# Graph attention on eight cores: other stage limits for the running maximum, and the x groups spread over more loads

**Profile.** How to read it: one execution, slowest core, us unless ns; L and a number is a source line. 1 busy time by engine, 2 the same in 40 slices (tenths; PEclk the granted TensorE clock), 3 DMA queues, 4 the chain that set the end, 5 groups by cost and what they waited for, 6 DMA issues and landing times.

```text
span 141.7 us, 2935 instructions; the slowest of 8 cores (140.3 to 141.8 us)
## 1 busy us (share of the span) xinstructions
PE 130.4 (92%) x1091; PEld 123.9 (87%) x1091; DVE 116.8 (82%) x304; ACT 42.8 (30%) x141; POOL 4.6 (3%) x13
## 2 busy tenths in 40 slices
PE   4978999999989899999999899999999999999930
PEld 2746899999989899999998899999999999999910
DVE  0599989899789699878888998778788797968983
ACT  3119500038800026870000026992000000164430
POOL 3001000000000000000000000000000000002121
PEclk9999999999999999999999999999999999999998
DMA  4899999999999999999999999999999999300111
GB/s 105 178 320 307 346 329 329 334 348 313 309 365 305 311 282 313 344 350 323 316 346 329 330 340 291 319 315 302 346 344 276 338 345 295 114 0 0 56 37 56
DMA packets 14637, 38.62 MB, mean 273 GB/s; under 512 B 1568, under 2 KB 4384, under 8 KB 14624
## 3 DMA queue, kind: packets, MB, share of 16 engines
q1 hardware_dynamic: 14624, 38.45, 85.1%
HBM read 37.91 MB, written 0.52 MB: 271 GB/s over the span
## 4 chain that ended last, share of the span: by engine, by line
DMA 39%; PE 38%; SPq 14%; DVE 5%; issue 1%; ACT 1%; DVEq 0%
DMA adj_sb<-adj_flat 39%; PE acc L308 36%; SPq L252 8%; SPq L239 5%; DVE wgt L633 2%; DVE work L702 1%; DVE stats L685 1%; DVE agg L677 1%; DVE work L712 0%; PE p_two L385 0%; ACT work L507 0%; ACT agg L513 0%; PE p_one L385 0%; PE acc L385 0%; SPq L262 0%
## 5 line engine op out<-in xcount | busy, mean ns | idle before, releaser
L308 PE MATMUL acc<-x_sb,wgt 128*128 128x129 f32 x896 | 103.7, 276 | 1.9 <-DVE wgt L633 1.8
L308 PEld LDWEIGHTS acc<-x_sb,wgt 128*128 128x128 f32 x896 | 101.4, 192 | 3.7 <-DVE wgt L633 3.2
L633 DVE SCALAR_TENSOR_TENSOR wgt<-p_one,g_cols,adj_sb 128x1024 f32<-128x1024 f32 (+2 forms) x48 | 47.1, 1014 | 8.4 <-DMA adj_sb<-adj_flat 7.3
L633 DVE SCALAR_TENSOR_TENSOR wgt<-p_two,g_cols,adj_sb 128x1024 f32<-128x1024 f32 (+1 forms) x29 | 35.9, 1245 | 5.1 <-DMA adj_sb<-adj_flat 4.7
L485 ACT ACTIVATE x_sb<-x_sb,q_cols 128x128 f32<-128x128 f32 x56 | 17.2, 420 | 0.1
L308 PEld LDWEIGHTS acc<-own_scaled,wgt 128*128 128x128 f32 x128 | 14.7, 192 | 1.5 <-POOL own_scaled L809 0.9
L308 PE MATMUL acc<-own_scaled,wgt 128*128 128x129 f32 x128 | 15.4, 279 | 0.6 <-ACT x_sb L465 0.5
L581 DVE CUSTOM_DVE_ANT_0 junk<-x_sb,work 128x128 f32<-128x128 f32 x64 | 14.6, 287 | 0.9 <-DMA x_sb<-x_flat 0.8
L451 ACT ACTIVATE g_cols<-gap 128x12 f32<-128x12 f32 (+2 forms) x4 | 0.8, 212 | 43.5 <-DVE gap L602 43.5
L492 ACT COPY sums<-acc 128x258 f32<-128x258 f32 (+2 forms) x4 | 1.5, 375 | 29.4 <-PE acc L308 29.4
L296 PE MATMUL acc<-zeros 128*128 128x387 bf16 x21 | 6.2, 437 | 1.9 <-POOL zeros L805 1.9
(11 more groups left out here) (68 smaller groups left out, 46.0 us busy)
## 6 DMA issues: line engine op xcount, KB each, us to landing
adj_sb<-adj_flat SPq DMA_DIRECT2D x52, 512.0 KB, 17.5
x_sb<-x_flat SPq DMA_DIRECT2D x16, 258.0 KB, 16.8
adj_sb<-adj_flat SPq DMA_DIRECT2D x12, 320.0 KB, 15.5
adj_sb<-adj_flat SPq DMA_DIRECT2D x12, 192.0 KB, 11.1
out<-work SPq DMA_DIRECT2D x2, 128.0 KB, 1.9
out<-work SPq DMA_DIRECT2D x1, 192.0 KB, 2.1
aw_sb<-a_and_w SPq DMA_DIRECT2D x1, 65.0 KB, 1.9
wgb_sb<-w_t_and_rows SPq DMA_DIRECT2D x1, 65.0 KB, 5.8
```

The source lines that it names most:

```text
L308: return nc.tensor.matmul(acc_of(b), wgt[:, t % SLOTS, b * P:(b + 1) * P], table_of(t), start=False, stop=t == NT - 1, skip_group_check=True)
L633: return nc.vector.scalar_tensor_tensor(out=wgt[:, t % SLOTS, part], in0=(p_two, p_one)[s % 2][:, part], scalar=g_cols[:, t:t + 1], in1=ad ...
```

**Timings so far.**

- time, median of 3 runs: 143.66 us (143.22 to 144.31)
- the profiled execution: 144.54 us, its slowest core's span 141.8 us
- spans of the cores: 140.3 to 141.8 us, granted clock 0.987 to 0.996
- TensorE matmul busy: 130.4 us (92%)
- VectorE busy: 116.8 us (82%)
- ScalarE busy: 42.8 us (30%)
- loads and stores: 38.45 MB on one hardware queue, 85.1% of 16 DMA engines' span
- adjacency load of 512 KB, issue to landing: 17.5 us (median of 52)
- x group of 258 KB, issue to landing: 16.8 us (median of 16)

**Task.**

```python
B, D = 8192, 128          # x: (8192, 128) float32, adj: (8192, 8192) int32, 0 or 1
Wh = x @ W_w.T
si, sj = Wh @ a1, Wh @ a2
e = si[:, None] + sj[None, :]
e = where(e >= 0, e, 0.2 * e)
alpha = softmax(where(adj == 0, -1e9, e), axis=1)
agg = alpha @ Wh
elu = where(agg > 0, agg, expm1(agg))
y = x + elu
out = (y - mean(y)) * rsqrt(var(y) + 1e-5) * gamma + beta      # per row
```

**Patch.** Stages of the running maximum are 16 tiles each instead of 12, 12, 16 and 24. Four x groups instead of three are loaded and scored ahead of the first adjacency tile. The other twelve groups follow after loads 1 to 42 instead of 1 to 34, three or four of them in each stage, and the next stages' maxima are begun after tiles 10, 26 and 42 instead of 6, 18 and 34. No function changes.

```diff
--- before.py
+++ after.py
@@ -33,13 +33,13 @@
 SPANS = [(0, 5), (5, OWN)]
 AHEAD = 4
 
-STAGES = [(0, 12), (12, 24), (24, 40), (40, NT)]
+STAGES = [(0, 16), (16, 32), (32, 48), (48, NT)]
 
 XB = 4
 GROUPS = [(t, XB) for t in range(0, NT, XB)]
 FIRST_GROUPS = STAGES[0][1] // XB
-X_AT = {1: 3, 3: 4, 6: 5, 12: 6, 14: 7, 16: 8, 18: 9, 24: 10, 26: 11, 28: 12, 30: 13, 32: 14, 34: 15}
-MAX_AT = {6: 1, 18: 2, 34: 3}
+X_AT = {1: 4, 4: 5, 7: 6, 10: 7, 16: 8, 19: 9, 22: 10, 26: 11, 32: 12, 35: 13, 38: 14, 42: 15}
+MAX_AT = {10: 1, 26: 2, 42: 3}
 
 
 def loads_of():
```

**Forecast.** The bound was the largest value, over tiles, of load arrival plus TensorE work left. From tile 33 to 43, 1.1 us gained against 0.82 us for one more group put the end 0.3 to 0.5 us earlier: 143.3 us, 142.0 to 144.9.

**After the run.** The kernel needs nearly the same time, 0.41% less.

The kernel took 143.38 us after the change (median of 22 runs) and 143.99 us before it (22 runs, beside them). The ratio is 0.9959, 95% interval 0.9941 to 0.9976: 0.6 us faster.

The account below looks back on a forecast made before the run.

Parts of the forecast that it names:

- the margin of about 1 us in the forecast: From tile 11 to tile 43: TensorE, 1 to 2 us late, still reaches tile 43 before its data, by only about 1 us.
- a VectorE that never catches up: First 16 tiles and stage change: packed scores delay VectorE, TensorE's lost start stays, about 145.4 us; slower by over 1%: 0.19.
- The sum that gave the forecast's gain: Tiles 33 to 43: TensorE gains 10 x 0.11 = 1.1 us on loads, one more group costs 0.82; end 0.3 to 0.5 us earlier.

**Why the prediction was right, and where its steps missed.**

**The main cause.** A tile is 128 columns of the adjacency, one load of 512 KB. Of the sixteen groups of x rows, those loaded during the walk stand later: 13 and no longer 15 or 16 of them are loaded and scored ahead of tiles 33 and 35, so fewer bytes of x stand ahead of the adjacency there, where the kernel before was held, and fewer scores ahead of the weights. The measured gain is 0.6 us (ratio 0.9959, 0.9941 to 0.9976). The new stage limits only allow this: with them alone, and the groups early, the ratio was 1.0001 (0.9978 to 1.0023), and that kernel differs from the changed one only in where the groups stand.

A group brings bytes for the load stream and scores for VectorE, and each was tried alone, on a chip where the kernel before took 146.55 us. With three of four tiles of the last six groups not loaded, all scores still made, the time fell by 3.4 us (0.9767, 0.9729 to 0.9806); but that shortens the whole stream, which the change does not. With three of four of their scores not made, all loads kept, it fell by 0.6 us (0.9962, 0.9940 to 0.9984). With the new limits, late scores and early loads no gain was seen (1.0007, 0.9973 to 1.0041), and seven of eight cores last waited for tile 35's load. So the later loads are needed for the gain as far as that trace tells; how much each of the two adds is open.

**Right for part of the cores: the critical place and where it goes.** The forecast read the chain of the kernel before as loads up to tile 33 and TensorE from there on, and said that tile 43 would become the critical one. On the core that took 141.8 us before, TensorE's last wait moved from tile 33, at 76.69 us, to tile 43, at 93.80 us, and its span to 141.0 us. But in that execution it is the only core held at tile 43. One is held at tile 40 (141.6 us, the slowest), two at the end of the load stream (121 us on one), the other four last wait before 68 us, one of them at 25 us (139.9 us). A tile that arrives 2 us earlier is worth only what lies between it and the next limit; that these other limits are what keeps the gain small is argued from the chains, no run takes one of them away.

**Right where it was tried: the later start is hidden.** The forecast had a fourth group to score and load ahead of the first tile, TensorE 1 to 2 us late by tile 11, and the end untouched by it. With only the first stage lengthened to 16 tiles the ratio was 1.0003 (0.9982 to 1.0024), while the first product on one core went from 12.28 to 14.09 us. In the change itself this was not tried apart. There the core whose chain has no wait after 25 us has its start on its path, and it ended 1.1 us before the core held at tile 43 (139.9 against 141.0 us), which fits the margin of about 1 us in the forecast.

**Mis-sized: TensorE's time for a tile.** The forecast took 1.74 us, from 92 records in a 10 us stretch. The count of a stretch holds also the records that only reach into it, and each lasts about 0.275 us, so it is two or three too high. The chain says 28.81 us for 256 records, 1.80 us for a tile of 16. Against 1.63 us for a load the margin is 0.17 us a tile and not 0.11: from tile 33 to 43 that is 1.7 - 0.82 = 0.9 us, where the forecast had 0.3 to 0.5. On the one core that went from tile 33 to tile 43, tile 43 began 1.0 us earlier than it could have before. The measured 0.6 us lies between; how it is made up of cores that are held at different places is open.

The same error hid a limit. With only the last stage limit moved to 48, and so six groups loaded from tile 8 to 18, the critical tile went to 19 on seven of eight cores and the ratio was 1.0010 (0.9988 to 1.0033), where I had expected a gain. The right rate explains this for the three cores on which the load came last; on the other five VectorE did.

The Trainium skill, page "TensorE: Matmul & The Clock Gate", section "Back-to-back issue gap", has N / 2.4 + 2.5 ns for an isolated matmul at the full clock, and its page "FP8 and Floating Point Precision", section "TensorE Precision Notes", four passes for a true fp32 product. An estimate from the two is 4 x 56.25 = 225 ns a product, 1.80 us a tile of eight. This trace agrees: 28.81 / 16 = 1.80 us. For a stream of weight loads and matmuls the same section of the Trainium skill has about 81 ns a matmul at N = 128, by which a tile would take some 2.6 us (an estimate, with four passes a product); the trace does not show that here.

**Mis-sized: the scoring.** The forecast took 1.5 us for a group by adding the durations of its operations. They overlap. The timeline of VectorE in the kernel before, core 6, shows their starts (start us, us, what, [idle before]); the last line is the weights of tile 35:

```profile
77.46 0.28 DVE L581 CUSTOM_DVE_ANT_0 junk<-x_sb,work 128x128 f32<-128x128 f32 x1
77.67 0.08 DVE L581 DVE_READ_ACCUMULATOR2_ANT s_cols<- 128x1 f32 x1
77.67 0.29 DVE L581 CUSTOM_DVE_ANT_0 junk<-x_sb,work 128x128 f32<-128x128 f32 x1
...
78.09 0.29 DVE L581 CUSTOM_DVE_ANT_0 junk<-x_sb,work 128x128 f32<-128x128 f32 x1
...
78.81 1.28 DVE L633 SCALAR_TENSOR_TENSOR wgt<-p_two,g_cols,adj_sb 128x1024 f32<-128x1024 f32 x1 [0.17 <-DMA adj_sb<-adj_flat]
```

One score starts 0.21 us after the other, so a group takes about 0.9 us. The two further groups that the change scores up to tile 11 cost 1.8 us and not 3, which made the risk of a VectorE that never catches up smaller than the forecast had it (an estimate; the backlog itself was not read).

**Left out: VectorE as a second limit.** The sum that gave the forecast's gain counted bytes alone. VectorE was nearly as tight. Already in the kernel before, on the core whose timeline stands above, VectorE was idle for only 0.17 us between the last group's work and the weights of tile 35 (the line at 78.81 us), where TensorE last waited. With the new limits and early groups it came last at tile 31 on all eight cores, where a group's scores and the preparation of the new stage fell together (68.2 to 71.6 us on one core). With only the last stage limit moved it came last on five cores. That fits what was measured: neither late scores with early loads nor the new limits alone gained anything, and the change moves loads and scores together. How its own 0.6 us divides between them is open: the change with its scores in pairs measured 0.9983 (0.9952 to 1.0013), beside 0.9968 (0.9942 to 0.9993) for the change on that chip, and the intervals overlap.

**What to carry to other kernels.**

Where a load stream and a compute stream run at nearly the same rate, find the tile with the latest arrival plus the compute still to do, for each core, and list the next tightest limits, the engine between the two streams among them: they cap what an earlier arrival is worth. A chain read on one core can name the load where on the others the engine comes last. Moving side loads back behind the critical tile helps only until the next of them binds, and loading them earlier for a longer stage can make an earlier tile critical. Take the rate of a back-to-back engine from its long pieces in the chain, not from the count of a stretch, and the cost of short operations from their starts, not from the sum of their durations.

**What the runs showed of the hardware.**

The eight cores of one execution are held at quite different places, though they do the same work. In the profiled execution after the change, spans ran from 139.9 to 141.6 us, with last waits at tiles from 6 to the end of the load stream. With the new stage limits and early groups, where VectorE is the limit, all eight were held at the same tile, 31.

TensorE's granted clock fell during the start of the change on four of eight cores, to a mean of 0.72 from 10 to 16 us, so part of that stretch at the lower level of 1.2 GHz; before the change it was 1.00 there on all eight. What TensorE did before is a wait for the first maximum, of 2.0 us on cores 3 and 5, whose clock fell; but core 6 waited 1.97 us as well, and its clock stayed at 1.00. The fall was seen only in kernels that load and score four groups ahead of tile 0, and not each time: with the first limit alone moved it was on three cores, with the changed kernel profiled again, on another chip, on none, and that chip measured 0.9968 for the change. What decides is open, and what the fall costs is not shown. The Trainium skill, page "TensorE: Matmul & The Clock Gate", section "What's actually happening", says that a throttled clock is the default state and that activity releases it; that the fall comes behind a wait fits this.

The stream of loads held 322 to 328 GB/s on every core from 40 to 80 us, before and after the change. On the chip where loads or scores were taken away or apart it was 317 to 323 GB/s in the same stretch, and the kernel before took 146.55 us there. The page "HBM Reference" of the Trainium skill, section "Specifications (TRN2)", states about 358 GB/s as a core's share of its HBM; the trace does not reach it, with 328 GB/s at most in that stretch.
